# Layer 1's attention takes transposes and V products by pairs of tiles; the feed-forward's selects contract over 128 rows

### What does this kernel compute?

```python
# layer 0, feed-forward: GPTQ weights, W[i,j] = sc[g[i],j] * (wq[i,j] - (zq[g[i],j] + 1))
return sc[g_idx] * (wq - zq[g_idx])
...
# layer 1, attention (causal), per head
q, k, v = x @ w_q, x @ w_k, x @ w_v
probs = softmax(mask(q @ k.T / sqrt(128)))
out = (probs @ v) @ w_o
...
# layer 1, feed-forward: base product with a bias, and low-rank experts
y = x @ W_base.T + b_base + experts(x)
```

### What does the change do?

In layer 1's attention the list of items goes by pairs of tiles. TensorE does a pair's items, both tiles' transposes, then both products with V. ScalarE and VectorE follow: at the second pair of a unit they first take the output of the unit before; ScalarE copies both tiles, then K, Q or V, then the exponentials; VectorE takes S, W and VT items first, then both low parts, then the rest.

The selects' operands are zero-filled to 128 rows (zeros and scales in tiles of their own), and the products contract over all of them, as does the bias product of layer 1's feed-forward.

```diff
     def scores_at(u):
...
         if u in (UNITS // 2, UNITS):
-            return 0, 1, 2, 3
+            return 0, 0, 1, 1
         if u == UNITS - 3:
             return 0, 0, 1, 1
-        return ((1, 3, 5, 6), (0, 1, 3, 5))[u % 2]
+        return ((1, 2, 3, 3), (0, 1, 2, 2))[u % 2]
...
+    SOON = ("S", "W", "VT")
     def steps(u, has_next):
         v = u + AHEAD
-        out = [[] for _ in range(KBS[u % 2])]
+        out = [[] for _ in range(KBS[u % 2] // 2)]
         if v < UNITS or has_next:
             for b, t in zip((3, 2, 1, 0), scores_at(u)):
                 out[t].append(("S", v, b))
+        if u == UNITS - 2 and has_next:
+            out[0].append(("VT", 0))
+        if u in (UNITS // 2, UNITS):
+            for c, t in enumerate((2, 2, 3, 3)):
+                out[t].append(("W", (4 if u == UNITS else 0) + c))
+        if u == UNITS - 3 and has_next:
+            out[1].append(("K", GH))
         j = (u + 3) // 2
...
+        if u % 2 and (j < GH or has_next):
+            out[2 if u == UNITS - 3 else 1].append(("Q", j))
+        if u == UNITS:
             out[0].append(("V", 0))
-            out[3].append(("V", 1))
...
+            out[1].append(("V", 1))
         return out
...
# ScalarE
+                    for pair, its in enumerate(steps(u, has_next)):
+                        if pair == 1 and u:
+                            high_out(g, place, u - 1)
+                        for kb in (2 * pair, 2 * pair + 1):
+                            n, c = first_tile[u] + kb, tile_col(u, kb)
+                            act.wait_ge(turned, g * TURN + (n + 1))
+                            act.wait_ge(pv_done, g * TURN + (n + 1))
+                            act.activation(pt_h[:, n % 4, c:HALF], tbank[n % 2][:, c:HALF], ACT.Copy).then_inc(pt_hi, 1)
+                        for it in its:
+                            if it[0] in ("K", "Q", "V"):
                                 item(g, place, it)
+                        for it in its:
+                            if it[0] == "S":
+                                item(g, place, it)
...
# VectorE
+                    for pair, its in enumerate(steps(u, has_next)):
+                        if pair == 1 and u:
+                            low_out(g, u - 1)
                         for it in its:
-                            if it[0] == "S":
+                            if it[0] in SOON:
                                 item(g, place, it, g * HIS + his)
...
+                        for kb in (2 * pair, 2 * pair + 1):
+                            n, c = first_tile[u] + kb, tile_col(u, kb)
+                            dve.wait_ge(pt_hi, g * TURN + (n + 1))
+                            dve.tensor_tensor(pt_l[:, n % 4, c:HALF], tbank[n % 2][:, c:HALF],
+                                              pt_h[:, n % 4, c:HALF].bitcast(F32), ALU.subtract).then_inc(pt_lo, 1)
                         v = u + NORM_AHEAD
-                        if kb == INVERT_AT[u % 2] and (v < UNITS or has_next):
+                        if pair == 0 and (v < UNITS or has_next):
                             invert(g, v)
                         for it in its:
-                            if it[0] != "S":
+                            if it[0] not in SOON:
                                 item(g, place, it, g * HIS + his)
...
# TensorE
+                    for pair, its in enumerate(steps(u, has_next)):
                         for it in its:
                             item(g, place, it)
...
+                        for kb in (2 * pair, 2 * pair + 1):
+                            n, c = first_tile[u] + kb, tile_col(u, kb)
+                            if kb == 0:
+                                pe.wait_ge(norm_done, g * (4 * UNITS) + 4 * (u + 1))
+                            pe.wait_ge(pt_lo, g * TURN + (n + 1))
+                            for b in range(c // P, 4):
+                                t = pe.transpose(tbank[n % 2][:, b * P:(b + 1) * P],
+                                                 block_of(u, b)[:, kb * P:(kb + 1) * P], ident[:, :])
+                            t.then_inc(turned, 1)
+                        for kb in (2 * pair, 2 * pair + 1):
+                            if kb >= LAG:
+                                times_v(g, place, u, kb - LAG)
+                            elif u:
+                                times_v(g, place, u - 1, KBS[(u - 1) % 2] + kb - LAG)
...
# feed-forward, selects
-                        pe.wait_ge(S["hot_copied"], f + 1)
-                        hot = hot_tile[:, par, 0:F]
-                        pe.matmul(zero_bank[0:F, :], hot[64:64 + GD, :], sel_dn[64:64 + GD, :], start=True, stop=True)
-                        mm = pe.matmul(scale_bank[0:F, :], hot[0:32 + GD, :], sel_dn[0:32 + GD, :], start=True, stop=True)
+                        pe.wait_ge(S["hot_copied"], f * 2 + 2)
+                        pe.matmul(zero_bank[0:F, :], zero_tile[:, par, 0:F], sel_dn[:, :], start=True, stop=True)
+                        mm = pe.matmul(scale_bank[0:F, :], hot_tile[:, par, 0:F], sel_dn[:, :], start=True, stop=True)
...
-                            pe.matmul(zo, zero_gu[0:64 + GD, (2 * c + i) * P:(2 * c + i + 1) * P], sel_gu[0:64 + GD, :, cols], start=True, stop=True)
-                            mm = pe.matmul(so, hot[0:32 + GD, :], sel_gu[0:32 + GD, :, cols], start=True, stop=True)
+                            pe.matmul(zo, zero_gu[:, rows], sel_gu[:, :, cols], start=True, stop=True)
+                            mm = pe.matmul(so, hot_gu[:, rows], sel_gu[:, :, cols], start=True, stop=True)
...
-        bias_parts, one_h = sb("bias_parts", [33, D], F32R), sb("one_h", [33, P], F32R)
+        bias_parts, one_h = sb("bias_parts", [P, D], F32R), sb("one_h", [P, P], F32R)
```

More of the change, by code:

```diff
@@ L924, in scores_at @@
     def scores_at(u):
-        if not one:
-            return ((0, 2, 4, 6), (0, 1, 3, 4))[u % 2]
         if u in (UNITS // 2, UNITS):
-            return 0, 1, 2, 3
+            return 0, 0, 1, 1
         if u == UNITS - 3:
             return 0, 0, 1, 1
-        return ((1, 3, 5, 6), (0, 1, 3, 5))[u % 2]
-    INVERT_AT = (0, 0) if one else (2, 1)
+        return ((1, 2, 3, 3), (0, 1, 2, 2))[u % 2]
     NORM_AHEAD = 1
-    LONG = ("K", "Q", "W", "VT")
+    SOON = ("S", "W", "VT")
     def steps(u, has_next):
         v = u + AHEAD
-        out = [[] for _ in range(KBS[u % 2])]
+        out = [[] for _ in range(KBS[u % 2] // 2)]
         if v < UNITS or has_next:
@@ L944, in steps @@
                 out[t].append(("S", v, b))
-        j = (u + 3) // 2
[L946 to L952, removed]
-            out[0].append(("V", 0))
-            out[3].append(("V", 1))
[L955 to L962, removed]
+        if u == UNITS - 2 and has_next:
[5 more added lines that the diff above has]
+            out[1].append(("K", GH))
+        j = (u + 3) // 2
+        if u % 2 and (j < GH or has_next):
+            out[2 if u == UNITS - 3 else 1].append(("Q", j))
+        if u == UNITS:
+            out[0].append(("V", 0))
+            out[1].append(("V", 1))
         return out
@@ L973, in schedule @@
     def schedule(has_next):
-        return [it for u in units_of(has_next) for tile in steps(u, has_next) for it in tile] + tail(has_next)
+        return [it for u in units_of(has_next) for pair in steps(u, has_next) for it in pair] + tail(has_next)
     start = [("K", 0), ("VT", 0), ("Q", 0), ("V", 0), ("V", 1), ("Q", 1)] if one else []
@@ L978, in attention @@
     first = list(start)
-    start += [it for u in range(2) for tile in steps(u, True) for it in tile]
+    start += [it for u in range(2) for pair in steps(u, True) for it in pair]
     N0, N = len(start), len(schedule(True))
@@ L1292, in unit @@
                 def unit(g, place, has_next, u):
[L1293 to L1296, removed]
-                                item(g, place, it)
[L1298 to L1309, removed]
+                    for pair, its in enumerate(steps(u, has_next)):
[8 more added lines that the diff above has]
+                            if it[0] in ("K", "Q", "V"):
+                                item(g, place, it)
+                        for it in its:
+                            if it[0] == "S":
+                                item(g, place, it)
                 def turn(g, place, has_next):
@@ L1392, in unit @@
                 def unit(g, place, has_next, u, his):
-                    for kb, its in enumerate(steps(u, has_next)):
+                    for pair, its in enumerate(steps(u, has_next)):
+                        if pair == 1 and u:
+                            low_out(g, u - 1)
                         for it in its:
-                            if it[0] == "S":
+                            if it[0] in SOON:
                                 item(g, place, it, g * HIS + his)
[L1398 to L1403, removed]
+                        for kb in (2 * pair, 2 * pair + 1):
[3 more added lines that the diff above has]
```

(38 more changed lines are left out.)

### What did one profiled run look like?

How to read it: one execution, slowest core, us unless ns; L and a number is a source line. 1 busy time by engine, 2 the same in 40 slices (tenths; PEclk the granted TensorE clock), 3 DMA queues, 4 the chain that set the end, 5 groups by cost and what they waited for, 6 DMA issues and landing times. The chain is left out here.

```text
span 1839.1 us, 28187 instructions
## 1 busy us (share of the span) xinstructions
PE 1684.2 (92%) x8926; PEld 1318.7 (72%) x8926; DVE 1057.1 (57%) x2342; ACT 801.9 (44%) x1784; POOL 654.2 (36%) x642
## 2 busy tenths in 40 slices
PE   4979999967999957999999999999999999999876
PEld 3845555455777735788888888888888888888765
DVE  3576777476555573545555645555646555455583
ACT  3137777743222232544434534534444444344433
POOL 3023212143333322534433533532543534444352
PEclk9979999988999978999999999999999999999988
DMA  3631111022112022000000000000000010000011
GB/s 116 143 58 43 31 27 20 2 87 81 41 46 76 0 66 79 7 24 30 23 6 29 23 6 29 23 6 29 23 21 14 23 34 6 23 11 12 1 47 46
DMA packets 64143, 64.66 MB, mean 35 GB/s; under 512 B 6739, under 2 KB 43345, under 8 KB 64060
## 3 DMA queue, kind: packets, MB, share of 16 engines
q1 hardware_dynamic: 64078, 63.85, 12.9%
HBM read 51.71 MB, written 11.69 MB: 34 GB/s over the span
## 5 line engine op out<-in xcount | busy, mean ns | idle before, releaser
L1191 POOL TENSOR_TENSOR a_probs<-a_probs,a_rinv 128x128 f32<-128x128 f32 (+7 forms) x256 | 285.6, 1147 | 597.4 <-DVE a_rinv L1383 597.4
L1400 DVE TENSOR_TENSOR a_pt_l<-bank,a_pt_h 128x256 fp32r<-128x256 f32 (+1 forms) x448 | 220.0, 499 | 387.0 <-ACT a_pt_h L1302 381.0
L1302 ACT ACTIVATE a_pt_h<-bank 128x256 fp32r<-128x256 f32 (+1 forms) x448 | 199.1, 445 | 537.2 <-PE bank L1540 535.9
L1344 DVE CUSTOM_DVE_ANT_0 a_probs<-slot,mask 128x1024 f32<-128x1024 f32 (+7 forms) x256 | 192.0, 753 | 57.4 <-PE slot L392 53.9
L1540 PE MATMUL bank<-ident,a_probs 128*128 128x128 f32 x1152 | 204.4, 278 | 16.1 <-DVE a_pt_l L1400 8.9
L841 DVE CUSTOM_DVE_ANT_0 a_junk<-slot,mask 128x128 f32<-128x128 f32 (+7 forms) x256 | 181.1, 752 | 57.8 <-PE slot L863 56.3
L1265 ACT ACTIVATE a_probs<-a_probs,a_low 128x1024 f32<-128x1024 f32 (+7 forms) x256 | 197.8, 777 | 19.2 <-DVE a_low L1344 15.9
L825 ACT ACTIVATE a_pt<-bank 128x512 f32<-128x512 f32 (+3 forms) x384 | 161.3, 499 | 55.5 <-PE bank L890 53.0
L1540 PEld LDWEIGHTS bank<-ident,a_probs 128*128 128x128 f32 x1152 | 142.4, 141 | 56.3 <-DVE a_pt_l L1400 23.4
L392 PE MATMUL bank<-a_pt_h,a_vh 128*128 128x256 f32 (+1 forms) x448 | 177.9, 397 | 0.0
L392 PE MATMUL slot<-a_kh,a_qh 128*128 128x512 f32 (+3 forms) x384 | 133.8, 348 | 12.8 <-DVE a_vt L1356 5.5
(11 more groups left out here) (313 smaller groups left out, 3658.5 us busy)
## 6 DMA issues: line engine op xcount, KB each, us to landing
wq_raw<-in_L_attn_w_q SPq DMA_DIRECT2D x32, 256.0 KB, 6.3
a_wo_raw<-in_L_attn_w_o SPq DMA_DIRECT2D x32, 256.0 KB
f_raw<-in_L_ffn_qweight_gu SPq DMA_DIRECT2D x80, 64.0 KB, 2.2
a_q_stack<-q_parts SPq DMA_DIRECT2D x30, 128.0 KB
f_raw<-in_L_ffn_qweight_down SPq DMA_DIRECT2D x10, 256.0 KB, 3.1
q_first<-q_parts SPq DMA_DIRECT2D x18, 128.0 KB, 4.5
acc<-in_L_attn_resid SPq DMA_DIRECT2D x2, 1024.0 KB
q_parts<-p_rh SPq DMA_DIRECT2D x8, 256.0 KB, 3.8
```

The costliest lines, as they stand in the source:

```text
L1191: pool.tensor_tensor(block_of(u, b), block_of(u, b), rinv[:, u % NB, b:b + 1].to_broadcast([P, width(u, b)]), ALU.mult).then_inc(norm_done, 1)
L1302: act.activation(pt_h[:, n % 4, c:HALF], tbank[n % 2][:, c:HALF], ACT.Copy).then_inc(pt_hi, 1)
L1344: dve.tensor_tensor_reduce(block_of(u, b), slot_of(n)[:, 0:w], mask[:, T - w:T], 1.0, 3e38, ALU.add, ALU.min, low[:, i, b:b + 1]).then_inc ...
L1400: dve.tensor_tensor(pt_l[:, n % 4, c:HALF], tbank[n % 2][:, c:HALF], pt_h[:, n % 4, c:HALF].bitcast(F32), ALU.subtract).then_inc(pt_lo, 1)
```

### How long did it take before?

| | |
|---|---|
| time, median of three | 1841.6 us (1840.37 to 1841.87) |
| the profiled execution: time, span | 1840.78 us, 1839.1 us |
| TensorE busy | 1684.2 us (92%) |
| VectorE, ScalarE, GpSimd busy | 57%, 44%, 36% |
| TensorE busy, 500 to 600 us (feed-forward) | 100.0 us |
| TensorE busy, 1100 to 1200 us (layer 1's attention) | 98.2 us |
| VectorE, ScalarE busy, 1100 to 1200 us | 57.3 us, 45.5 us |

### What was expected?

TensorE was taken to bound the kernel where the change acts: 1841.6 us less 18 (tiles by twos) and 24 (selects and bias), plus 70 of new waits, gave about 1870 us, range 1815 to 1905.

### Faster or slower?

The edit cost 3.2% of the run time.

The kernel after took 1898.7 us (median of four, 1897.5 to 1904.8) against 1841.7 us before: the ratio is 1.0315, 95% interval 1.0291 to 1.0339, so it is 57 us slower.

| stretch, read from the traces | before | after | difference |
|---|---|---|---|
| feed-forward, first select after the stage's start to the last select of zeros for the gate and up weights | 437.6 to 629.5 us | 437.9 to 616.2 us | -13.6 |
| layer 1's attention, first read of V to last product with V | 710.0 to 1745.2 us | 696.6 to 1800.8 us | +69.0 |
| from there to the end of the span | 93.9 us | 94.9 us | +1.0 |

A forecast was written before the change was run, and what follows sets the result against it.

The forecast's parts named there:

- Q: Layer 1's attention: TensorE waits 1.2 us for Q's PSUM slot, free after 4.0 us, three times per head.
- K: Layer 1's attention, units with two score blocks in each of the first two pairs: K is held back about 3.5 us.
- V's halves: Layer 1's attention, same units and same sum as for K: V's two halves are held back 5 us together.
- the first output product: Layer 1's attention, by the same sum as for K: the first output product is held back 2 us.
- The 1 us elsewhere: Layer 1's attention: 1 us of further waiting at other places, counted in the 15 us per head.
- the two savings: TensorE's shorter work: 18 us at tiles in layer 1's attention, 24 us at feed-forward selects, bias and first selects.
- Waits, +70 us: Layer 1's attention: 15 us idle per head against 3, some 90 us in all, taken as 70 since waits overlap.
- Half of the tiles lose 0.08 us, -18 us: Layer 1's attention: by twos, half of 448 tiles lose the first product's extra 0.08 us after transposes, 18 us.
- Selects and bias, -24 us: Feed-forward: selects over full rows save 2.2 us per tile, 22 us in ten tiles; bias and first selects about 2.

### Why the prediction came out as it did

The kernel became 57 us slower because in layer 1's attention the output's low part had been put ahead of the score minimums on VectorE, and because Q's slot was asked for again too soon. The change stood at 1.0315 of the kernel before. Moving that one line back behind the minimums brought it to 1.0013 (1847.7 us), with 53.6 us less in layer 1's attention, 33.6 of them idle time of TensorE and 20.0 work that had run at half clock; placing the score blocks so that Q's slot is spared brought it to 1.0166 (1877.5 us), with 24.5 us less there, 17.1 of them idle time; both, with the output's copy on ScalarE ahead of two exponentials, to 0.9819 (1813.1 us), below the kernel before.

**Direction and mechanism: right.** The forecast said that waits for PSUM slots would outweigh the shorter work, and worked out where. Waits per occurrence in the trace, idle time of TensorE alone: Q 0.85 us (forecast 1.2), K 2.44 (3.5), V's halves 0.28 + 1.17 + 2.17 (5 together), the first output product 1.30 (2). About 0.17 us belongs to each beside it, since the profile lets a busy matmul run on past the start of the next. All were named, all forecast too long, by a fifth to a third. For Q the forecast listed four operations that add up to 3.3 us and said that they free the slot after 4.0; in a unit of the trace it is free 3.8 us after Q's end (1190.05 to 1193.84), since the copies wait for the first transposes. The 1 us elsewhere did not come: no long wait has another place.

**Size: wrong, by half.** It gave 1870 us, 28 us slower; 57 were measured. The steps that failed are the two savings, and what was missed is their 28 us. The waits came out at the forecast's number by luck.

- *Waits, +70 us (90 by its own sum, cut because waits overlap):* the stretch of layer 1's attention became 69.0 us longer. The number holds by luck, since two errors of 20 us cancel: TensorE's idle time rose by 49.9 us (34.6 to 84.5), not 70, and its busy time by 19.1 us. The latter is the clock, which the forecast did not have. At V's second wait the granted clock fell to 0.50 and TensorE did a 512-wide product in 0.63 us, not 0.40, until some 6 us after the hole. With the low part moved back the clock stayed at 1.00 and busy time fell by 20.0 us. The Trainium skill, page "TensorE: Matmul & The Clock Gate", section "HAM oscillation — how this bites in real kernels", describes waits between bursts of matmuls that halve the clock of the work after them. This trace agrees: waits of 1.17 and 2.17 us, then a granted clock of 0.50.
- *Half of the tiles lose 0.08 us, -18 us:* this saving does not exist. The forecast took the long first product for the price of going from transposes to products. By these sums it belongs to the transposes. From the first transpose to the second product, less one ordinary product, before and after give the same price per block. In the timeline of the kernel before:

```profile
1304.48 0.60 PE L1540 MATMUL bank<-ident,a_probs 128*128 128x128 f32 x4
1304.84 0.48 PE L392 MATMUL bank<-a_pt_h,a_vh 128*128 128x512 f32 x1
1305.15 0.40 PE L392 MATMUL bank<-a_pt_l,a_vh 128*128 128x512 f32 x1
...
1307.36 0.38 PE L1540 MATMUL bank<-ident,a_probs 128*128 128x128 f32 x2
1307.49 0.47 PE L392 MATMUL bank<-a_pt_h,a_vh 128*128 128x512 f32 x1
1307.80 0.39 PE L392 MATMUL bank<-a_pt_l,a_vh 128*128 128x512 f32 x1
```

  Four blocks: 1305.15 - 1304.48 - 0.23 = 0.44 us; two blocks: 0.21; and in the kernel after, eight blocks of a pair: 1182.86 - 1181.86 - 0.12 = 0.88. All are 0.11 us per block. The same was summed from start to start over layer 1's attention (from 745 us on), for the kernel with the new selects and single tiles (1831.5 us) and for that with pairs in the mended order (1813.1 us), taking off 0.11 us per block and the ordinary spacings of the products (0.23 us at 512 columns, 0.12 at 256). What a tile's first product with V takes beyond that falls from 33.0 us with single tiles to 13.8 us with pairs, and what the transposes take rises from -31.6 to -12.4 us: 19 us lost and 19 gained. Pairs in the mended order still take 17.0 us less there than single tiles (1019.5 against 1036.5). The trace shows shorter waits: the weight loads of the transposes waited 23.2 us for low parts with single tiles, 8.9 us with pairs, and from the start of a tile's last product with V to the next start it took 91.1 us in all with single tiles, 75.2 with pairs. Since the two differ in other orders too, how much of the 17 us is due to pairs stays open.
- *Selects and bias, -24 us:* with only these products changed and the attention left as it was the kernel took 1831.5 us, 0.9912 of before (13 to 16 us less); the feed-forward is 13.6 us shorter in the trace. The direction was right: contracting over all 128 rows, the selects start 0.12 us apart instead of 0.31. The Trainium skill, page "TensorEngine Tiling (Array Packing)", section "Key Properties", says that changing the array's tiling mode drains it. The spacings before agree with that, but no run here separates the drain from other costs of partial rows. From one tile's first select to that of the next it takes 18.44 us instead of 20.11, a gain of 1.67 us where the forecast had 2.2. The size was off further since the first tile's gain went into a longer wait for the next tile's weights (0.59 us before, 2.78 after: their words were unpacked at 445.4 us before and at 445.8 after), and the 1.67 us are net of a new wait in each tile for VectorE's addition (0.2 us idle, about 0.35 from start to start). The bias gave nothing: from the last V product to the end took 93.9 us before, 94.9 after.

The two savings were overstated by 18 and by about 10 us: 28 us, which is what the forecast missed, while the two errors in the waits cancel.

### What carries over to other kernels?

When several items share two PSUM slots, what frees a slot must not stand in an engine's list behind work that frees none: one line moved on VectorE was worth 53.6 us of 1104.2. A wait can cost more than its length: here the half clock behind one added 20.0 us. And before a long first product is taken for a price of switching, measure from the start of the group before it to the second product: a cost that moves between neighbours saves nothing when the groups are merged.

### What did the runs show of the hardware?

- An idle stretch of 1.17 us and then one of 2.17 us, with 1.52 us of work in the 4 us from 1134 to 1138, took the granted clock from 1.00 to 0.50, in each of seven heads. That cost nearly 3 us of busy time per head, 20.0 us in all. With the output's low part moved back, the hole of 1.18 us alone left the clock at 1.00.
- One hole of 2.44 us before K's projection left the clock at 1.00 in all seven heads of the kernel after. With only Q's slot spared, the same hole took it to 0.50 for 3.4 us in four of the seven heads (1077.21: a 512-wide product of 0.63 us) and left it in three. The length of the hole alone does not decide it; what does is not shown.
- Transposes of 128x128 float32 blocks cost 0.11 us each at full clock whether 2, 4 or 8 stand in a row (with the longer first product behind them), though the profile gives a single one a duration of 0.28 us.
- Selects over 42 or 74 rows cost 0.31 us to the next start with 256 columns (0.21 the first of four), where 128 rows cost 0.12: less contraction was dearer.
